# Start and last three bodies of an eight-batch pipeline put in lists of their own

### What does this kernel compute?

```python
def _L0_attn_ref(X, Wq, Wk, Wv, Wc, Ltri):
    Q = (X @ Wq.T).reshape(Bsz, Lq, H, d)   # H = 16, d = 8; K and V likewise
    KV = jnp.einsum('blhd,blhe->blhde', K, V)
    KVc = jnp.cumsum(KV, axis=1)
    Y = jnp.einsum('blhd,blhde->blhe', Q, KVc)
    Lm = Ltri * mask
    Bm = Lm @ jnp.swapaxes(Lm, -2, -1)
    Y = jnp.einsum('hed,blhd->blhe', Bm, Y)
    return Y.reshape(Bsz, Lq, Dm) @ Wc.T

def _L0_ffn_ref(x, w_gate, w_up, w_down):   # fp4_linear quantises both operands by blocks of 16
    gate = fp4_linear(x, w_gate)            # 128 -> 352
    y = fp4_linear(x, w_up)
    h = jax.nn.silu(gate) * y
    return fp4_linear(h, w_down)

def _L1_attn_ref(x, w_attn, w_proj):        # rotary q and k, 16 heads
    mask = (diff >= 0) & (diff <= WINDOW)   # WINDOW = 64
    attn = jax.nn.softmax(scores, axis=-1)
    y = jnp.einsum('bhqk,bkhd->bqhd', attn, v).reshape(Bb, Tt, Cc)
    return y @ w_proj.T

def _L1_ffn_ref(x, ...):                    # hidden size 512, ternary weights with row scales
    h = jax.nn.silu(_tlin(x, w1_w, w1_s)) * _tlin(x, w2_w, w2_s)
    h = jax.nn.gelu(_tlin(h, h1_w, h1_s), approximate=False)
    h = jax.nn.gelu(_tlin(h, h2_w, h2_s), approximate=False)
    return _tlin(h, w3_w, w3_s)

x = _layernorm(x + _L0_attn_ref(x, ...), axis=-1)
x = _layernorm(x + _L0_ffn_ref(x, ...), axis=-1)
x = _layernorm(x + _L1_attn_ref(x, ...), axis=-1)
x = _layernorm(x + _L1_ffn_ref(x, ...), axis=-1)
```

### What was edited?

PROLOGUE is replaced by HEAD, which also has all that the cyclic list did in body 0; the steps of batch 1 that are in HEAD are skipped in body 1. Bodies 6 to 9 are written out as TAIL. Bodies 1 to 5 keep ORDER. Within the new lists steps change place, among them turns of weights, fills and d_normed; one more fill, f_ffn of batch 6, part 1, comes ahead of b_out of that batch. TensorE's wait for the last copies of the weights moves from a_gate to a_turnq. The lines of TAIL that aren't shown follow ORDER closely.

```diff
-        A_STEPS = [step[1:] for step in sorted(ORDER, key=lambda step: -step[0]) if step[1][0] == "a"]
-
-
-        PROLOGUE = [
-            (0, "a_turn"), (0, "a_proj", 0), (0, "a_proj", 1), (0, "a_weights", 2), (0, "a_weights", 3),
-            (0, "a_scores", 0), (0, "a_scores", 1), (0, "a_weights", 4), (0, "a_scores", 2), (0, "a_scores", 3),
-            (0, "a_weights", 5), (0, "a_weights", 6), (0, "a_state", 0), (0, "a_weights", 7), (0, "a_state", 1),
-            (0, "a_weights", 8), (0, "a_values", 0), (0, "a_values", 1), (0, "a_weights", 9), (0, "a_weights", 10),
-            (0, "a_y", 0), (0, "a_y", 1), (0, "a_weights", 11), (0, "a_y", 2), (0, "a_weights", 12), (0, "a_y", 3),
-            (0, "a_weights", 13), (0, "a_weights", 14), (0, "a_norm"), (0, "a_weights", 15), (0, "a_weights", 16), (0, "a_weights", 17),
-            (0, "a_normed"), (0, "a_fill", 1), (1, "a_turn"), (0, "a_quant"), (1, "a_proj", 0), (0, "a_fill", 0), 
-            (0, "a_turnq"), (0, "a_gate", 0), (0, "a_up", 0), (0, "a_gate", 1), (0, "a_up", 1), (0, "a_gate", 2),
-            (0, "a_up", 2), (0, "a_quanth", 0, 0), (0, "a_gate", 3), (1, "a_proj", 1), (0, "a_up", 3),
-            (0, "a_quanth", 0, 1), (0, "a_fill", 2), (0, "a_fill", 3), (0, "a_turnh", 0), (0, "a_quanth", 1, 0), (0, "a_quanth", 1, 1), (0, "a_fill", 4), (0, "a_fill", 5), (0, "a_turnh", 1),
-            (0, "a_down"), (0, "a_norm2"), (1, "a_scores", 0), (1, "a_scores", 1), (0, "a_normed2"),
+
+
+        HEAD = [
+            (0, "a_turn"), (0, "a_proj", 0), (0, "a_proj", 1), (0, "a_weights", 2), (0, "a_weights", 3), (0, "a_scores", 0),
+            (0, "a_scores", 1), (0, "a_scores", 2), (0, "a_scores", 3), (0, "a_state", 0), (0, "a_weights", 4),
+            (0, "a_state", 1), (0, "a_weights", 5), (0, "a_weights", 6), (0, "a_values", 0), (0, "a_values", 1),
+            (0, "a_weights", 7), (0, "a_weights", 8), (0, "a_weights", 9), (0, "a_y", 0), (0, "a_weights", 10),
+            (0, "a_y", 1), (0, "a_weights", 11), (0, "a_y", 2), (0, "a_y", 3), (0, "a_norm"), (0, "a_weights", 12),
+            (0, "a_fill", 1), (0, "a_weights", 13), (1, "a_turn"), (0, "a_normed"), (0, "a_weights", 14), (1, "a_proj", 0),
+            (0, "a_quant"), (0, "a_weights", 15), (0, "a_weights", 16), (0, "a_weights", 17), (0, "a_turnq"),
+            (0, "a_gate", 0), (0, "a_up", 0), (0, "a_gate", 1), (0, "a_up", 1), (0, "a_gate", 2), (0, "a_up", 2),
+            (0, "a_gate", 3), (0, "a_up", 3), (0, "a_quanth", 0, 0), (0, "a_quanth", 0, 1), (0, "a_turnh", 0),
+            (0, "a_quanth", 1, 0), (0, "a_fill", 0), (0, "a_fill", 3), (0, "f_ffn", 0), (0, "a_quanth", 1, 1),
+            (0, "a_turnh", 1), (0, "a_down"), (0, "a_norm2"), (1, "a_proj", 1), (0, "a_normed2"), (0, "a_fill", 4),
+            (0, "b_turn"), (1, "a_scores", 0), (0, "b_proj"), (1, "a_scores", 1), (0, "b_values", 0), (1, "a_scores", 2),
+            (0, "b_values", 1), (0, "b_turnqk"), (1, "a_scores", 3), (0, "b_max", 0), (1, "a_state", 0), (0, "b_max", 1),
+            (1, "a_state", 1), (1, "a_values", 0), (0, "b_max", 2), (1, "a_values", 1), (0, "a_fill", 2), (0, "b_max", 3),
+            (0, "b_split"), (1, "a_y", 0), (1, "a_y", 1), (0, "b_turnm"), (1, "a_y", 2), (1, "a_y", 3), (0, "a_fill", 5),
+            (1, "a_norm"), (0, "b_score", 0), (1, "a_normed"), (0, "b_score", 1), (0, "b_weigh", 0), (0, "b_score", 2),
+            (1, "a_quant"), (0, "b_weigh", 1), (0, "b_out", 0), (0, "b_norm", 0), (0, "b_weigh", 2),
         ]
-        IN_PROLOGUE = {(name, *which) for j, name, *which in PROLOGUE if j == 1}
-
-        def prologue(steps):
-            for j, name, *which in PROLOGUE:
-                if name in steps:
-                    prologue_step(steps, j, name, which)
+
+        TAIL = [
+            (5, "b_normed", 0), (6, "a_turnq"), (5, "b_out", 1), (6, "a_gate", 0), (6, "a_up", 0), (5, "f_quad", 0),
+            (5, "b_norm", 1), (5, "f_ffn", 1), (6, "a_gate", 1), (5, "b_normed", 1), (6, "a_up", 1), (4, "d_normed"),
+            (5, "c_turn"), (6, "a_gate", 2), (6, "a_up", 2), (5, "c_gate", 0), (6, "a_gate", 3), (5, "c_gate", 1),
+            (5, "c_gate", 2), (6, "a_up", 3), (5, "c_gate", 3), (5, "f_quad", 1), (5, "c_hidden", 1, 0, 0),
+            (6, "a_quanth", 0, 0), (6, "a_quanth", 0, 1), (5, "c_hidden", 1, 0, 1), (5, "c_hidden", 1, 1, 0),
...
+            (7, "a_norm"), (6, "b_score", 0), (6, "f_ffn", 0), (6, "b_score", 1), (6, "b_weigh", 0), (6, "b_score", 2),
+            (7, "a_normed"), (6, "b_weigh", 1), (7, "a_quant"), (6, "f_ffn", 1), (6, "b_out", 0), (6, "b_norm", 0),
+            (7, "a_turnq"), (6, "b_weigh", 2), (6, "b_normed", 0), (6, "b_out", 1), (7, "a_gate", 0), (6, "f_quad", 0),
+            (7, "a_up", 0), (6, "b_norm", 1), (7, "a_gate", 1), (6, "b_normed", 1), (7, "a_up", 1), (6, "c_turn"),
+            (7, "a_gate", 2), (7, "a_up", 2), (6, "c_gate", 0), (7, "a_gate", 3), (6, "c_gate", 1), (7, "a_up", 3),
+            (6, "c_gate", 2), (6, "c_gate", 3), (6, "c_hidden", 1, 0, 0), (6, "f_quad", 1), (7, "a_quanth", 0, 0),
...
+            (6, "d_out", 3), (6, "d_norm"), (7, "b_turnm"), (7, "b_score", 0), (7, "f_ffn", 0), (7, "b_score", 1),
+            (7, "b_weigh", 0), (7, "b_score", 2), (7, "b_weigh", 1), (7, "b_out", 0), (7, "b_norm", 0), (7, "b_weigh", 2),
+            (7, "b_normed", 0), (7, "b_out", 1), (7, "b_norm", 1), (7, "f_ffn", 1), (7, "b_normed", 1), (7, "f_quad", 0),
+            (7, "c_turn"), (7, "c_gate", 0), (7, "c_gate", 1), (7, "c_gate", 2), (7, "c_gate", 3), (7, "f_quad", 1),
+            (7, "c_hidden", 1, 0, 0), (7, "c_hidden", 1, 0, 1), (6, "d_normed"), (7, "c_hidden", 1, 1, 0),
+            (7, "c_hidden", 1, 1, 1), (7, "c_hidden", 1, 2, 0), (7, "f_quad", 2), (7, "c_hidden", 1, 2, 1),
+            (7, "c_hidden", 1, 3, 0), (7, "c_hidden", 1, 3, 1), (7, "c_hidden", 2, 0, 0), (7, "c_hidden", 2, 0, 1),
+            (7, "c_hidden", 2, 1, 0), (7, "c_hidden", 2, 1, 1), (7, "d_hidden", 2, 2, 0), (7, "d_hidden", 2, 2, 1),
+            (7, "d_hidden", 2, 3, 0), (7, "d_hidden", 2, 3, 1), (7, "d_out", 0), (7, "d_out", 1), (7, "d_out", 2),
+            (7, "d_out", 3), (7, "d_norm"), (7, "d_normed"),
+        ]
+        FIRST, LAST = 1, 6
 
 
         def prologue_step(steps, j, name, which):
-            steps[name](j, *which)
+            if name in steps:
+                steps[name](j, *which)
 
         def ffn_bank(j, k):
 
@@ -361,13 +404,16 @@
         def body(steps, i):
             for shift, name, *which in ORDER:
                 idx = i + shift
-                early = idx == 1 and (name, *which) in IN_PROLOGUE
-                if name in steps and not early and not (idx >= B or idx < (name[0] == "a")):
+                if name in steps and 0 <= idx < B and (idx, name, *which) not in HEAD:
                     steps[name](idx, *which)
 
         def all_bodies(steps):
-            for i in range(B + 2):
+            for j, name, *which in HEAD:
+                prologue_step(steps, j, name, which)
+            for i in range(FIRST, LAST):
                 body(steps, i)
+            for j, name, *which in TAIL:
+                prologue_step(steps, j, name, which)
 
         def since(eng, s, count):
 
...
             def a_turnq(j):
                 pe.wait_ge(v["qx"], 10 * (j + 1))
-                turn(ffn_bank(j, TURNQ_BANK), lambda t: xq[:, t, :], p["xqT"])
-
-            def a_gate(j, t):
-                if j == 0 and t == 0:
+                if j == 0:
                     pe.wait_ge(w_act, (len(turns) + 1) // 2)
                     pe.wait_ge(w_dve, len(turns) // 2)
                     pe.wait_ge(w_lo, len(lows))
+                turn(ffn_bank(j, TURNQ_BANK), lambda t: xq[:, t, :], p["xqT"])
+
+            def a_gate(j, t):
                 if t == 0:
```

More of the change, by code:

```diff
@@ new lines, in build @@
+        TAIL = [
[4 more added lines that the diff above has]
+            (6, "a_quanth", 0, 0), (6, "a_quanth", 0, 1), (5, "c_hidden", 1, 0, 1), (5, "c_hidden", 1, 1, 0),
+            (5, "c_hidden", 1, 1, 1), (5, "c_hidden", 1, 2, 0), (6, "a_turnh", 0), (6, "a_quanth", 1, 0), (5, "f_quad", 2),
+            (6, "a_quanth", 1, 1), (5, "c_hidden", 1, 2, 1), (5, "c_hidden", 1, 3, 0), (5, "c_hidden", 1, 3, 1),
+            (5, "c_hidden", 2, 0, 0), (6, "a_turnh", 1), (5, "c_hidden", 2, 0, 1), (6, "a_down"), (7, "a_turn"),
+            (5, "c_hidden", 2, 1, 0), (7, "a_proj", 0), (5, "c_hidden", 2, 1, 1), (6, "a_norm2"), (6, "b_turn"),
+            (7, "a_proj", 1), (6, "a_normed2"), (6, "b_proj"), (6, "b_values", 0), (5, "d_hidden", 2, 2, 0),
+            (6, "b_values", 1), (7, "a_scores", 0), (7, "a_scores", 1), (6, "b_turnqk"), (7, "a_scores", 2),
+            (7, "a_scores", 3), (6, "b_max", 0), (7, "a_state", 0), (5, "d_hidden", 2, 2, 1), (6, "b_max", 1),
+            (7, "a_state", 1), (5, "d_hidden", 2, 3, 0), (6, "b_max", 2), (7, "a_values", 0), (5, "d_hidden", 2, 3, 1),
```

(15 more changed lines are left out.)

### Where does the old version spend its time?

The page is one execution under the profiler, slowest core; times in us unless marked ns, Lnnn a source line. Parts: engine busy times, 40 slices in busy tenths (PEclk is TensorE's granted clock), DMA queues, the critical chain, the costliest instruction groups (busy, mean ns, idle before and its releaser), DMA issues.

```text
span 832.9 us, 28218 instructions
## 1 busy us (share of the span) xinstructions
PE 729.0 (88%) x13019; PEld 556.3 (67%) x13019; DVE 518.1 (62%) x1081; ACT 360.7 (43%) x593; POOL 52.2 (6%) x107
## 2 busy tenths in 40 slices
PE   4877778999899998999899998999899998978695
PEld 3754556677757776677667776687667775656575
DVE  5656646856667657856677656955776756844430
ACT  3333233554344533663344543662454444622252
POOL 1010000000110011000100011000100011000100
PEclk9986989999999999999999999999999999989998
DMA  7000000000000000000000000000000000000000
GB/s 231 3 14 1 2 17 4 0 2 3 4 2 26 3 4 3 26 1 4 4 1 26 3 5 2 26 2 4 4 0 26 4 3 3 13 2 2 2 13 14
DMA packets 13494, 10.54 MB, mean 13 GB/s; under 512 B 752, under 2 KB 12096, under 8 KB 13376
## 3 DMA queue, kind: packets, MB, share of 16 engines
q1 hardware_dynamic: 13376, 8.74, 3.5%
HBM read 6.64 MB, written 2.10 MB: 10 GB/s over the span
## 4 chain that ended last, share of the span: by engine, by line
PE 58%; DVE 28%; ACT 5%; issue 3%; POOL 2%; SPq 1%; DMA 1%; DVEq 0%; ACTq 0%; POOLq 0%
PE bank L1194 4%; PE bank L1205 4%; PE bank L1198 3%; PE bank L1195 3%; PE bank L947 3%; PE quad L1052 3%; PE bank L1175 2%; PE bank L1011 2%; DVE shared L643 2%; DVE q_amax L633 2%; PE bank L964 2%; DVE rope_c L799 2%; POOL ln_rs L433 2%; PE quad L1023 2%; PE bank L1132 2%
## 5 line engine op out<-in xcount | busy, mean ns | idle before, releaser
L1194 PE MATMUL bank<-hid_f,hh_T 128*128 128x512 f32 x256 | 109.2, 426 | 0.0
L1195 PE MATMUL bank<-hid_f,hh_T 128*128 128x512 f32 x256 | 100.8, 394 | 0.0
L1198 PE MATMUL bank<-hid_f,hh_T 128*128 128x512 f32 x256 | 100.5, 392 | 0.0
L786 DVE TENSOR_REDUCE max_w<-quad 128x16 f32<-128x1536 f32 x32 | 56.2, 1757 | 42.7 <-PE quad L1065 42.7
L1194 PEld LDWEIGHTS bank<-hid_f,hh_T 128*128 128x128 f32 x256 | 48.4, 189 | 11.9 <-issue 0.2
L1198 PEld LDWEIGHTS bank<-hid_f,hh_T 128*128 128x128 f32 x256 | 48.2, 188 | 11.0
L1195 PEld LDWEIGHTS bank<-hid_f,hh_T 128*128 128x128 f32 x256 | 48.4, 189 | 8.5
L431 POOL TENSOR_TENSOR ln_ve<-ln_mv,eps 128x4 f32<-128x4 f32 (+1 forms) x40 | 8.0, 199 | 734.5 <-DVE ln_mv L692 734.5
L825 DVE TENSOR_TENSOR hid_f<-shared,hid_f 128x512 fp32r<-128x512 f32 x64 | 42.8, 687 | 11.3 <-ACT hid_f L567 10.0
L590 ACT ACTIVATE hid_q<-bank,s_cols 128x512 f32<-128x512 f32 x16 | 11.0, 688 | 79.5 <-PE bank L1198 79.5
L558 ACT ACTIVATE hh_nat<-quad 128x1920 f32<-128x1920 f32 x16 | 28.4, 1772 | 36.2 <-PE quad L1111 36.2
(11 more groups left out here) (223 smaller groups left out, 1658.4 us busy)
## 6 DMA issues: line engine op xcount, KB each, us to landing
x_in<-in_L_attn_X_dram SPq DMA_DIRECT2D x8, 256.0 KB, 2.8
hh_nat<-in_L_ffn_h_w_dram SPq DMA_DIRECT2D x2, 1024.0 KB
out_dram<-x_out SPq DMA_DIRECT2D x8, 256.0 KB, 2.4
shared_w<-in_L_ffn_w_w_dram SPq DMA_DIRECT2D x2, 256.0 KB
cst<-in_consts_dram SPq DMA_DIRECT2D x1, 436.0 KB, 3.3
x<-in_L_ffn_w_w_dram SPq DMA_DIRECT2D x1, 256.0 KB
yT_w<-in_L_attn_w_attn_dram SPq DMA_DIRECT2D x1, 192.0 KB, 2.6
shared_w<-in_L_ffn_w_down_dram SPq DMA_DIRECT2D x1, 176.0 KB, 2.6
```

The lines of the kernel that those rows point to most:

```text
L786: dve.tensor_reduce(max_w[:, t, :, :], by_head(quad).rearrange("p r m k n -> p r m (k n)"), AX.X, ALU.max, negate=True).then_inc(v["max"], 1)
L1194: pe.matmul(ps, w[:, 0, k, :], x[:, 0, k, :], start=(k == 0), stop=False)
L1195: pe.matmul(ps, w[:, 1, k, :], x[:, 0, k, :], start=False, stop=False)
L1198: last = pe.matmul(ps, w[:, 0, k, :], x[:, 1, k, :], start=False, stop=(k == NK - 1))
```

### What were the times without the change?

| what | number |
|---|---|
| median of 3 runs | 834.71 us (833.15 to 836.97) |
| profiled execution, its own time | 834.63 us |
| span of the profile | 832.9 us |
| TensorE busy (PE) | 729.0 us, 88% |
| weight loads of TensorE (PEld) | 556.3 us, 67% |
| VectorE busy (DVE) | 518.1 us, 62% |
| ScalarE busy (ACT) | 360.7 us, 43% |
| mean granted clock | 0.97 |

### What happened to the run time?

Slower: a run takes 0.84% more time than it did.

The changed kernel took 840.83 us, the median of 4 runs (840.44 to 841.42), against 833.97 us for the kernel before (4 runs, 833.15 to 836.97). The ratio is 1.0084, 95% interval 1.0059 to 1.0110: slower. The profiled execution took 840.5 us, its span 838.7 us.

A forecast was written before the change was run, and what follows sets the result against it. TensorE was taken as nearly the limit in the middle, so only the start, up to about 137 us, and the last three bodies could move: 834.7 - 2 (start) - 2 (end) = about 830.5 us, range 824 to 836.

The forecast's parts named there:

- One weight turn fewer brings the output product 1.5 to 2.5 us forward.: In the start, ahead of the product with the output weights: freed copies and waits give 1.5 to 2.5 us.
- The fill gone gives 1.1 us, the copies behind the quantising cost 1.1 us.: Start, before the quantised rows' turn: 1.1 us gained without the 1.37 us fill, 1.1 us lost to gate_T and down_T copies.
- strongest way to the other side: Fills leaving batch 0's feed-forward and eight ScalarE copies before b_turn's copy cost 5 us, gains lost: about 838 us; slower: 0.10.
- From 84 to 120 us nothing changes.: From 84 to 120 us neither TensorE nor VectorE is full; the deciding chain stays almost the same, so no gain taken.
- Ten faster matmuls at the end give 2 us.: Last body: a fill moved just before c_turn closes idle time; some ten matmuls at 0.19 us less give 2 us.

### Why was the prediction wrong?

The forecast was 830.5 us with a range of 824 to 836; measured were 840.83 us, a ratio of 1.0084 to the kernel before. The sign was wrong, and the range did not hold the time.

**The main cause is the new start.** With the whole new start and the old last bodies the kernel took 840.83 us against 835.65, a ratio of 1.0065 (1.0032 to 1.0097), and 1.0058 without its longest execution; with the old start and the new last bodies it was 1.0023 (0.9996 to 1.0050). Together that is about the whole 1.0084, though the two intervals overlap. The two profiles agree: of the 5.8 us between their spans, 5.26 were there by the second reciprocal of batch 0 (143.02 against 137.76 us), near the end of body 0. The table takes the start apart, from the first turn of weights behind their load (20.55 us after, 21.36 before). The last two columns give the range over the eleven profiled executions with the order of before or of after in that stretch; where a stretch was itself changed by fills or by moving the clearing, that one is left out. In the third row old or new holds for the order up to the turn and for the gates together; with one of the two new it was 7.92 to 9.61 us.

| stretch of batch 0, each from the one above | before, us | after, us | old order there | new order there |
|---|---|---|---|---|
| weight turn to product with the output weights | 22.49 | 23.35 | 22.49 to 24.77 | 22.05 to 23.59 |
| to the turn of the quantised rows (a_turnq) | 12.41 | 14.28 | 11.45 to 12.41 | 13.73 to 14.28 |
| to the quantising of the hidden rows | 6.81 | 10.33 | 6.41 to 6.81 | 10.28 to 10.37 |
| to b_turn | 25.22 | 22.21 | 23.88 to 25.22 | 22.20 to 22.22 |
| to the second maximum | 15.62 | 18.74 | 15.62 to 16.51 | 17.18 to 18.77 |
| to the second reciprocal | 33.85 | 33.56 | 32.50 to 34.81 | 33.22 to 36.28 |
| sum | 116.40 | 122.47 | | |

So the loss lies between the output product and the quantising of the hidden rows; what follows gains and loses 3 us each. That the order up to a_turnq alone makes the loss is not settled: with nothing else changed the ratio was 1.0020 (0.9996 to 1.0045), and two executions with the same list up to the reciprocal needed 122.28 and 117.60 us, as far apart as the effect.

**"One weight turn fewer brings the output product 1.5 to 2.5 us forward."** This is the step that failed first. The lists have not one but three turns fewer ahead of the product, and still the gain did not come. In the two profiles the product came 0.86 us later, 23.35 us after the first weight turn (43.90 - 20.55) where it had come at 22.49 (43.85 - 21.36). That is within what one and the same list varies by: four executions with the old order gave 22.49 to 24.77 us, on average 23.56, and seven with the new one 22.05 to 23.59, on average 23.00. By this estimate from their averages 0.56 us was gained, not 1.5 to 2.5. After the change TensorE stands still for 1.55 us within the last part of a_y, the matmuls ahead of the product, before for 0.56 us, and the trace names nothing that it waits for; why is open.

**"The fill gone gives 1.1 us, the copies behind the quantising cost 1.1 us."** The cost was right, the gain in part luck. From the end of quantising to the turn it was 1.17 us before and 1.31 after. But of the four executions with the old order only two had the fill in the way (1.17 and 1.13 us), the others had 0.22 and 0.44 us. And the forecast left out GpSimd. The moved weight turns let its clearing of a buffer, 1.80 us, run beside VectorE's normalising, which took 2.30 us instead of 1.12. With the clearing held back it took 1.12 us again, and the turn followed the product 0.81 us sooner. All in all the turn was 2.73 us late in the profile (37.63 against 34.90): 0.86 at the product, 0.55 as the product itself took 1.71 us instead of 1.16, 1.18 in the normalising and 0.14 behind the quantising.

**The first gates were not in the sum.** The quantising of the hidden rows began 6.25 us late (47.96 against 41.71), 3.52 us more than the turn, for two reasons. First, the gates were slow, which is 2.14 us by the third product of gates on VectorE (8.51 us after the turn instead of 6.37). The first two pairs of matmuls took 1.54 and 1.38 us where they had taken 0.83 and 0.76; the granted clock was 0.67 and 0.77 in the two stretches from 56 to 68 us where it had been 1.00, and TensorE had stood idle for 4.48 us ahead of the turn. Before, the lower clock had fallen on the first projection of batch 1 ahead of the turn, which took 3.78 us there and 1.99 us after the change. Second, the new list puts the quantising behind the fourth gate instead of the third, which is the other 1.38 us (68.07 - 66.69). That part does not hang on the clock: with the gates in the new order but fast, the quantising started 1.62 us after the third product, before 0.44. The prediction named lost clock as its strongest way to the other side, 838 us, through the fills taken out of the feed-forward stage and eight ScalarE copies. The side was right and the place wrong: with only the order from the first gates to the end of body 0 new, which holds those moves, the ratio was 0.9996 (0.9970 to 1.0023), and the copy behind b_turn began 0.70 us after it in both profiles. Four fills more just ahead of the turn brought the quantising about 1 us nearer to the product (23.64 us instead of 24.61), but the clock fell again within the gates; why it fell there stays open.

The Trainium skill, TensorE: Matmul & The Clock Gate, section "What's actually happening", says that the throttled state is the default and that activity releases it. The drop from 1.00 (50 to 56 us) to 0.67 (56 to 62 us) with 4.48 us of idling between agrees in direction; but with the four fills the idle time was 1.00 us, and the clock fell to 0.69 (59 to 62 us) all the same.

**"From 84 to 120 us nothing changes."** It did, in both directions, and the two cancelled. With the fills just ahead of it a_down took 2.94 us, in all seven executions with that order, and 3.93 to 5.16 with the old one; b_turn came 22.21 us after the quantising instead of 25.22. But from b_turn to the second maximum it was 18.74 us instead of 15.62. There the scores of batch 1 stand ahead of b_proj, which began 2.49 us after b_turn (93.21 - 90.72) instead of 1.35 (89.64 - 88.29); the rest of the 3.12 us is not taken apart. The clock of 0.50 from 108 to 116 us is no net loss: the kernel before had 0.57 from 116 to 124 us, and from the second maximum to the second reciprocal the two took 33.56 and 33.85 us. With only this part of the order new the reciprocal was 0.93 us early (115.47 against 116.40).

**"Ten faster matmuls at the end give 2 us."** They became faster, most of them 0.23 us instead of 0.43. But the two fills ahead of c_turn took 1.71 us each, at a clock of 0.50, and stood on the chain. From the last b_norm matmuls to c_turn it was 4.63 us instead of 3.80 (793.99 - 789.36 and 787.28 - 783.48), from c_turn to d_out 32.78 instead of 33.63: 0.83 us lost, 0.85 us gained, so nothing in this profile. Over all profiles that stretch took 36.6 to 37.4 us with the new last bodies (seven) and 37.4 to 38.5 with the old ones (four), by their averages 0.8 us less, not 2; and with the last bodies alone new the whole kernel was no faster (1.0023).

### What carries over to other kernels?

A reordering that takes work off the chain can move TensorE's idle time to a worse place: look where the granted clock is low, and whether the work there is on the chain, before and after. A low clock in the new trace is a cost only if the old one had none like it a little further on. When steps move on one engine, ask what they release on the others, since a buffer that GpSimd clears can come to run beside VectorE. A fill costs its own length when it stands on the chain, 1.71 us here at the lower clock. Where the kernel before spreads as wide as the effect, compare within one chip, and read the same stretch in several executions of the same list before a difference is put down to the list: here two of them stood 4.68 us apart.

### What was not expected of the hardware?

Of four tensor_scalar of VectorE, 128x128 in f32, the longest took 1.73 us beside GpSimd's clearing of a buffer of 128x2048 f32 in SBUF, and the shortest, behind it, 0.33 (the tile view of the changed kernel: shortest, median, longest in ns):

```profile
L745 DVE TENSOR_SCALAR x<-ln_a,ln_mv,ln_rs x4: 329/934/1726, 49.2 to 51.2; 128x128 f32<-128x128 f32 x4
```

The Trainium skill, SBUF — State Buffer, section "Who interferes with whom", says that tensor_scalar can run in a mode that needs the port pair which VectorE and GpSimd share, and that whoever issues first holds the pair for the whole instruction while the other is blocked. The trace agrees: the clearing ran from 49.05 to 50.85 us, and the first tensor_scalar from 49.21 to 50.94 us, just past its end. In all six executions of the change and its variants in which the two ran side by side the four took 2.02 to 2.30 us, and with the clearing elsewhere 1.11 to 1.12 us in five. That they ran in that mode no trace here shows.
